# Attention, experts and linear transformer on one core: two reordered passes, and expert stages with four up banks and one down bank

## Chip, cores and metric

One Trainium2 chip, one of its cores. The metric is the device time of one execution in microseconds (us), the median of several runs. All data are float32 at the kernel's edges. Engine names: TensorE (PE), VectorE (DVE), ScalarE (ACT), GpSimd (POOL) and SyncE (SP), which issues the DMAs.

## The reference

Eight sequences of 512 tokens by 128 channels pass through four stages: attention `a`, experts `ffn`, transformer `b`, experts `ffn` again.

```
# attention: 16 heads of 64, chunks of 128
SK = jnp.cumsum(ok, axis=2) + SK_state[:, :, None]      # ok = kk (x) vk, per token
norm = jnp.sqrt(jnp.sum(SK * SK, axis=(-2, -1), keepdims=True)) + 1e-08
y = jnp.einsum('bhni,bhnji->bhnj', q, SKn)              # the query, later rotated
scores = jnp.einsum('bhqd,bhkd->bhqk', Qr, Kr) * scale  # causal softmax follows
return out @ w_out + b_out

# experts: 16, the 8 best of each token, and one shared
scores = jax.nn.sigmoid(gates.astype(jnp.float32))
h = jax.nn.silu(hg) * hu
y = jnp.einsum('bsed,bse->bsd', ye, combine)            # plus the shared expert

# transformer: 6 layers, 16 heads of 8, causal linear attention in chunks of 128
scores = jnp.einsum('bhcim,bhcjm->bhcij', Qc, Kc)       # masked
num = jnp.einsum('bhcij,bhcjd->bhcid', scores, Vc) + jnp.einsum('bhcim,bhcmd->bhcid', Qc, kv_pre)
h1 = _layer_norm(out + a, g1[l], be1[l])
out = _layer_norm(h1 + y, g2[l], be2[l])
```

## The kernel before

One program runs on every engine, and nothing schedules it at run time: each engine works through a list written out by hand and waits on semaphores. A PSUM bank has a semaphore `filled`, raised by TensorE, and one `emptied`, raised by the engine that reads it out; a step that fills a bank waits (`free`) until the last reader is done, and a reader waits (`full`, `ready`) for the fill.

**Attention (0 to about 1360 us).** 8 pairs of heads by 8 sequences give 64 slots; a slot overlaps the start of one sequence with the end of the one before it. TensorE's order in a slot is `AttentionPlan.SLOT`, ScalarE's is `ACT`, VectorE's `DVE`, GpSimd's `POOL`. The steps of TensorE that matter here:
- P0 to P3 (L457): projections, of tokens split in a rounded part `x_hi` and a remainder `x_lo`, both made by GpSimd (L400, L403) in the slot before.
- Yi, Yj (L475) and Ys (L563): the output of the cumulated state for the query. All three add into one pair of banks, and the first of Yj and the first of Ys wait until TensorE's own work before them is complete (`a_y_intra`). ScalarE copies the result out (`a_y_own`, L684).
- inc (L575): sums of the state's norm, from VectorE's product (L769) and scan (L772).
- S0 to S3 (L599, L603): scores of the four tiles of 128 queries, T0 to T3 (L618) the turned probabilities, which ScalarE copies to SBUF (L692), W0 to W3 (L632) their product with the values.

**Transformer (1709 to 3050 us).** 6 layers by 8 sequences, 48 slots, with one order for TensorE, SP and GpSimd (`TransformerPlan.SLOT`) and others for ScalarE (`ACT`) and VectorE (`DVE`); `LEAD`, `FIRST`, `TAIL` and `END` are the slots at the start and end of a run or layer. `turn` (L1146) transposes the tokens of the slot's sequence, ScalarE copies them out as `oT` (L1307), and `project` (L1156) multiplies them with the weights. `att` (L1236) turns the attention output of the sequence before, which VectorE divides last in its step `nums` (L1504). `S0` and `S1` (L1100) are the scores of the two halves, read by VectorE into `t_mixed` (L1484), `A0` and `A1` (L1120, L1124) their product with the values. `h1` (L1252) turns the first layer norm's result. In layer 0 the tokens have to be normalised first; for later sequences GpSimd's `power` and VectorE's `second_part` (L1386) and `first_part` (L1370 to L1377) do it as part of the step S1.

**Experts (1360 to 1703 us and 3050 to 3399 us).** 8 groups, a sequence each, by 17 experts (i = 0 is the shared one). For each expert TensorE issues three gate products (L1703, bank `ps_g`), three up products (`ps_u`, three banks) and, BEHIND = 3 experts later, three down products (L1716) that add into `ps_y` (two banks, one a group). Between up and down lie silu on ScalarE (L1813), the product with the routing shares on GpSimd (L1849), the product with up on VectorE (L1965), and the split of the result in `h_hi` (ScalarE, L1798) and `h_lo` (VectorE, L1941), of which there are three each. The next up product into a bank waits for `h_lo` of three experts before. When a group is done ScalarE copies `ps_y` out (`copy_y`, L1791), TensorE turns it back (`back`, L1724) into the same bank, and VectorE adds it to x (`add`, L1933). The routing of later groups is spread over the experts by the table `at`: `turn` of the tokens (L1672), `route` (L1684), `turn_shares` (L1696), all through the bank `ps_t`.

## Time and profile before

| | us |
|---|---|
| median of 3 runs | 3400.91 (3398.37 to 3407.23) |
| the profiled execution | 3400.49, its span 3398.7 |
| attention, TensorE busy | 1278.08 of the first 1380 |
| experts, first pass | 313.01 of 350 |
| transformer | 1200.07 of 1320 |
| experts, second pass | 311.00 of 349 |

How to read the rows below. The windows view gives for each stretch its start and end, its length, and for each engine the busy time and instructions; PEclk is the clock granted to TensorE as a share of full speed. The timeline gives start, duration, engine, line, operation, output <- inputs, shapes and how many instructions are joined in the row; in brackets stands the idle time just before, with what ended it. "issue" there means that the engine waited for nothing that the profile shows. Matmuls are pipelined: a row's span holds the tail of its last one, so that the next row can start before it ends, and distances between starts are the surer measure. The waits view gives engine, tile and line, the engine and tile waited for, and then the time in all, the number of waits and the longest. PEld is TensorE's weight load, which runs beside its matmuls.

### The profile page before, as it was taken

The numbers are of one execution on the slowest core, as the hardware profiler recorded it, in microseconds if no ns is written. First come the engines' busy times: TensorE is split into PE (matmuls) and PEld (weight loads), VectorE is DVE, ScalarE is ACT, GpSimd is POOL, SyncE is SP. The second block draws the span as 40 slices with busy tenths as digits, with TensorE's granted clock in tenths as the row PEclk, the third lists the DMA queues.
The fourth block names the chain that finished last, engine by engine and source line by source line (L and its number), as shares of the span: only waits on it lengthen the run. The fifth ranks groups of instructions, "written<-read, shape, count | busy, mean of one in ns | idle before, by whom it ended". The sixth has DMA issues, their size and how long they took to land. (4 is left out here: it accounts for less than half of the span.)

```text
span 3398.7 us, 125252 instructions
## 1 busy us (share of the span) xinstructions
PE 3102.2 (91%) x53104; PEld 2312.0 (68%) x53104; DVE 2502.3 (74%) x6181; ACT 1960.1 (58%) x4062; POOL 1294.2 (38%) x1036
## 2 busy tenths in 40 slices
PE   7999999999999998799968999999999999967999
PEld 5777777777777776577736666666666666645777
DVE  6767776767676776777658888888888888847776
ACT  4666666666666666566544555555555555525665
POOL 4433333333333333355523333333333333334555
PEclk9999999999999999899989999999999999988999
DMA  3000000000000000233310000000000000002343
GB/s 112 27 32 29 34 30 30 29 32 27 32 27 32 27 30 24 82 110 110 100 33 3 3 18 3 4 17 3 18 3 12 9 3 3 3 1 88 116 121 101
DMA packets 75973, 129.36 MB, mean 38 GB/s; under 512 B 11424, under 2 KB 21152, under 8 KB 75040
## 3 DMA queue, kind: packets, MB, share of 16 engines
q1 hardware_dynamic: 75424, 121.36, 10.9%
q8 instruction: 428, 7.01, 0.8%
q14 instruction: 121, 0.99, 0.1%
HBM read 85.15 MB, written 2.62 MB: 26 GB/s over the span
## 5 line engine op out<-in xcount | busy, mean ns | idle before, releaser
L704 ACT ACTIVATE a_prob<-a_s,a_shift,a_scale 128x128 f32<-128x128 f32 (+3 forms) x512 | 312.3, 614 | 242.3 <-DVE a_shift L801 232.3
L1849 POOL TENSOR_TENSOR ffn_weighed<-ffn_silu,ffn_shares 128x512 f32<-128x512 f32 x256 | 333.4, 1305 | 263.4 <-ACT ffn_silu L1813 241.3
L798 DVE TENSOR_REDUCE a_neg_max<-a_s 128x2 f32<-128x256 f32 (+3 forms) x256 | 209.1, 817 | 282.5 <-PE a_s L603 282.4
L420 POOL TENSOR_TENSOR a_k_sin<-a_k_swap,sin_swap 128x512 f32<-128x512 f32 x64 | 85.3, 1332 | 752.2 <-DMA a_k_swap<-a_k_own 752.2
L1032 POOL TENSOR_TENSOR t_rstd<-t_var_eps,minus_half 128x4 f32<-128x4 f32 x96 | 97.8, 1018 | 671.2 <-DVE t_var_eps L1422 671.2
L1965 DVE TENSOR_TENSOR ffn_ps_u<-ffn_weighed,ffn_ps_u 128x512 f32<-128x512 f32 x256 | 177.5, 693 | 154.6 <-POOL ffn_weighed L1849 152.3
L1337 ACT COPY t_num<-t_n 128x512 f32<-128x512 f32 x96 | 56.3, 586 | 402.8 <-PE t_n L1124 402.3
L1484 DVE TENSOR_TENSOR t_mixed<-t_s,upto 128x512 f32<-128x512 f32 x384 | 237.8, 681 | 10.6 <-PE t_s L1100 10.6
L1813 ACT ACTIVATE ffn_silu<-ffn_ps_g 128x512 f32<-128x512 f32 x272 | 163.6, 602 | 126.9 <-PE ffn_ps_g L1703 110.8
L692 ACT COPY a_probT<-a_t 128x128 f32<-128x128 f32 (+3 forms) x512 | 194.2, 434 | 65.0 <-PE a_t L618 62.4
L1798 ACT CAST ffn_h_hi<-ffn_ps_u 128x512 fp32r<-128x512 f32 x272 | 159.4, 586 | 124.5 <-DVE ffn_ps_u L1965 119.6
L599 PE MATMUL a_s<-a_keys,a_query 64*128 64x128 f32 (+3 forms) x1024 | 205.3, 478 | 4.1 <-ACT a_prob L704 4.1
L1124 PE MATMUL t_n<-t_mixed,t_v_pad 128*32 128x64 f32 x6144 | 183.4, 221 | 8.2 <-DVE t_mixed L1484 5.1
L632 PE MATMUL a_z<-a_probT,a_tok 128*64 128x128 f32 x2560 | 187.1, 285 | 2.7 <-ACT a_probT L692 2.7
L1941 DVE TENSOR_TENSOR ffn_h_lo<-ffn_ps_u,ffn_h_hi 128x512 fp32r<-128x512 f32 x272 | 185.8, 683 | 0.5 <-ACT ffn_h_hi L1798 0.5
L1266 PE MATMUL t_w<-t_w,t_hid 128*128 128x128 f32 x1536 | 184.2, 278 | 2.1 <-DVE t_hid L1523 2.1
L1266 PEld LDWEIGHTS t_w<-t_w,t_hid 128*128 128x128 f32 x1536 | 175.1, 192 | 11.6 <-issue 11.6
L1042 POOL TENSOR_TENSOR t_scaled<-t_xn,t_rows 128x512 f32<-128x512 f32 x96 | 122.3, 1274 | 141.9 <-DVE t_xn L1429 141.9
L1124 PEld LDWEIGHTS t_n<-t_mixed,t_v_pad 128*32 128x32 f32 x6144 | 142.5, 110 | 48.2 <-issue 45.1
L1429 DVE TENSOR_SCALAR t_xn<-t_o_bias,t_mean_var,t_rstd 128x128 f32<-128x128 f32 x384 | 118.9, 371 | 55.5 <-POOL t_rstd L1032 55.5
L1453 DVE COPY t_v_pad<-t_v_tok 64x256 f32<-64x256 f32 x192 | 155.4, 810 | 5.6 <-PE t_n L1124 3.6
L1120 PE MATMUL t_n<-t_phi_q,t_kv 128*32 128x64 f32 x5376 | 159.0, 220 | 0.0
(233 smaller groups left out, 8930.7 us busy)
## 6 DMA issues: line engine op xcount, KB each, us to landing
ffn_shares<-ffn_spread SPq DMA_DIRECT2D x256, 256.0 KB, 3.2
a_k_swap<-a_k_own SPq DMA_DIRECT2D x128, 128.0 KB, 2.3
a_y_swap<-a_y_own SPq DMA_DIRECT2D x128, 128.0 KB, 2.0
staged<-in_pairs SPq DMA_DIRECT2D x8, 384.0 KB, 3.5
t_next<-in_t_w SPq DMA_DIRECT2D x12, 256.0 KB
t_next_rows<-in_t_rows SPq DMA_DIRECT2D x6, 448.0 KB
x<-in_x SPq DMA_DIRECT2D x8, 256.0 KB, 5.8
out<-x SPq DMA_DIRECT2D x8, 256.0 KB, 3.8
```

The lines of the kernel that those rows point to most:

```text
L599: nc.tensor.matmul(ps[f"s{h}"][:, 0:(c + 1) * P], query[slot.parity][rows(1 - h), own], keys[slot.parity][rows(1 - h), 0:(c + 1) * P], sta ...
L632: t = nc.tensor.matmul(ps["z"][rows(h), c * P:(c + 1) * P], values[:, j, P + h * HD:P + (h + 1) * HD], probT[c % 2][:, h, j * P:(j + 1) * ...
L692: nc.scalar.copy(probT[c % 2][:, :, 0:(c + 1) * P] .rearrange("p h (j s n) -> p h j s n", s=2, n=HD)[:, :, :, half, :], ps[f"t{half}"][:, ...
L704: nc.scalar.activation(prob[c % 2][h][:, 0:(c + 1) * P], ps[f"s{h}"][:, 0:(c + 1) * P], ACT.Exp, bias=shift[:, k:k + 1], scale=scale[slot. ...
L798: nc.vector.tensor_reduce(neg_max[:, two], ps_s[:, :, 0:(c + 1) * P], AX.X, ALU.max, negate=True).then_inc(s["negs"], 1)
L1124: mm = nc.tensor.matmul(ps[bank][strip(r), at], v_pad[:, u, 4 * t + r, :, :].rearrange("p h n -> p (h n)"), mixed[t][r // 2 * 2 + u % 2][: ...
L1266: t = nc.tensor.matmul(ps["w1"][:, chunk(c)], hid[f][:, chunk(c)], w_2[:, f, :], start=f == 0, stop=f == FT - 1)
L1484: nc.vector.tensor_tensor(mixed[t_][r][:], ps[f"s{r}"][:].rearrange("p (u h n) -> p u h n", u=TILES, h=2), mem["upto"][:].unsqueeze(1).uns ...
L1813: nc.scalar.activation(silu[n % 2][:], ps_g[n % 2][:], ACT.Silu).then_inc(silu_done, 1)
L1849: nc.gpsimd.tensor_tensor(weighed[n % 2][:], silu[n % 2][:], shares[k % RING][:], ALU.mult).then_inc(weighed_done, 1)
L1941: nc.vector.tensor_tensor(h_lo[n % 3][:], ps_u[n % 3][:], h_hi[n % 3][:].bitcast(F32), ALU.subtract).then_inc(lo_done, 1)
L1965: nc.vector.tensor_tensor(ps_u[n % 3][:], (weighed if i else silu)[n % 2][:], ps_u[n % 3][:], ALU.mult).then_inc(hid_done, 1)
```

## The change

In attention TensorE's order from St on changes from `T1 Yi Yj Ys S3 W0 T2 inc W1 W2` to `Yi T1 Yj W0 Ys S3 T2 W1 inc W2`, and ScalarE's from `Ys T1` to `T1 Ys`. TensorE at the end of a slot before (a_t are T1 and T2, a_z are W0, W1 and W2):

```order
L540 MATMUL a_a<-a_tok 64x64 x8
L618 MATMUL a_t<-ident,a_prob_0 128x64 [waits a_emptied_s0,a_emptied_t1,a_emptied_t0]
L618 MATMUL a_t<-ident,a_prob_0 128x64 x3
L618 MATMUL a_t<-ident,a_prob_1 128x64 [waits a_emptied_s1]
L618 MATMUL a_t<-ident,a_prob_1 128x64 x3
L475 MATMUL a_a<-a_lin,a_tok 64x64 [waits a_emptied_a1,a_emptied_a0]
L475 MATMUL a_a<-a_lin,a_tok 64x64 x15
L475 MATMUL a_a<-a_lin,a_tok 64x64 [waits a_y_intra]
L475 MATMUL a_a<-a_lin,a_tok 64x64 x15
L563 MATMUL a_a<-a_qv,a_state 64x64 [waits a_emptied_a2,a_y_intra]
```

and now:

```order
L540 MATMUL a_a<-a_tok 64x64 x8
L475 MATMUL a_a<-a_lin,a_tok 64x64 [waits a_emptied_a1,a_emptied_a0]
L475 MATMUL a_a<-a_lin,a_tok 64x64 x15
L618 MATMUL a_t<-ident,a_prob_0 128x64 [waits a_emptied_s0,a_emptied_t1,a_emptied_t0]
L618 MATMUL a_t<-ident,a_prob_0 128x64 x3
L618 MATMUL a_t<-ident,a_prob_1 128x64 [waits a_emptied_s1]
L618 MATMUL a_t<-ident,a_prob_1 128x64 x3
L475 MATMUL a_a<-a_lin,a_tok 64x64 [waits a_y_intra]
L475 MATMUL a_a<-a_lin,a_tok 64x64 x15
L632 MATMUL a_z<-a_probT,a_tok 64x128 [waits a_emptied_z,a_emptied_t1,a_emptied_t0]
L632 MATMUL a_z<-a_probT,a_tok 64x128
L563 MATMUL a_a<-a_qv,a_state 64x64 [waits a_emptied_a2,a_y_intra]
```

T1 now stands between the halves of L475 and W0 ahead of L563; by the new list W1 also stands ahead of inc, with W2 alone behind it.

In the transformer S1 goes from the end of a slot to behind `turn` of the next one, on TensorE and on VectorE, and `turn` and `project` swap the banks w0 and w1. In layer 0 `power`, `second_part` and `first_part` go with S0 instead of S1. TensorE at a border between slots of a later layer, before:

```order
L1124 MATMUL t_n<-t_mixed_3,t_v_pad 32x64 x2
L1100 MATMUL t_s<-t_qz,t_phi_k 64x128 [waits t_emptied_s2,t_emptied_s3,t_emptied_s1,t_emptied_s0]
L1100 MATMUL t_s<-t_qz,t_phi_k 64x128 x31
L1146 MATMUL t_w<-ident,o 128x128 [waits t_emptied_w0,t_o_new]
L1146 MATMUL t_w<-ident,o 128x128 x3
L1236 MATMUL t_n<-ident,t_att 128x128 [waits t_emptied_n0,t_emptied_n1,t_emptied_w0]
```

and now:

```order
L1124 MATMUL t_n<-t_mixed_3,t_v_pad 32x64 x2
L1146 MATMUL t_w<-ident,o 128x128 [waits t_emptied_w1,t_o_new]
L1146 MATMUL t_w<-ident,o 128x128 x3
L1100 MATMUL t_s<-t_qz,t_phi_k 64x128 [waits t_emptied_s3,t_emptied_s2,t_emptied_s0,t_emptied_s1]
L1100 MATMUL t_s<-t_qz,t_phi_k 64x128 x31
L1235 MATMUL t_n<-ident,t_att 128x128 [waits t_emptied_n0,t_emptied_n1,t_emptied_w0]
```

The turn of the tokens (L1146) is issued ahead of the scores S1 (L1100); att (L1236, now L1235) still follows.

In the expert stages there are four up banks, four `h_hi` and `h_lo`, and down follows four experts behind. `ps_y` is one bank, so the first down of a group waits until the last group's result is copied out. `back` turns into `ps_t`, so it, `turn` and `turn_shares` wait for each other's readers. ScalarE's queue at the start of a middle group, before and now (ffn_yT is copy_y; L1813 and L1798 are L1822 and L1805 now):

```order
L1813 ACTIVATE ffn_silu<-ffn_ps_g 128x512
L1798 CAST ffn_h_hi<-ffn_ps_u 128x512
L1813 ACTIVATE ffn_silu<-ffn_ps_g 128x512
L1798 CAST ffn_h_hi<-ffn_ps_u 128x512
L1791 COPY ffn_yT<-ffn_ps_y 128x512
```

and now:

```order
L1822 ACTIVATE ffn_silu<-ffn_ps_g 128x512
L1805 CAST ffn_h_hi<-ffn_ps_u 128x512
L1798 COPY ffn_yT<-ffn_ps_y 128x512
L1822 ACTIVATE ffn_silu<-ffn_ps_g 128x512
L1805 CAST ffn_h_hi<-ffn_ps_u 128x512
```

The copy stands one silu and one h_hi earlier, at the start of i = 4 instead of its end.

```diff
-    SLOT = ("P0 T3 S0 P1 W3 inv P2 S1 L outs T0 P3 weights S2 Xn St T1 Yi Yj Ys S3 W0 T2 inc W1 W2").split()
+    SLOT = ("P0 T3 S0 P1 W3 inv P2 S1 L outs T0 P3 weights S2 Xn St Yi T1 Yj W0 Ys S3 T2 W1 inc W2").split()
-    ACT = "P0 T3 S0 P1 P2 inv S1 T0 P3 N S2 Ys T1 T2 S3".split()
+    ACT = "P0 T3 S0 P1 P2 inv S1 T0 P3 N S2 T1 Ys T2 S3".split()
...
-    SLOT = ("turn att project values Wo mapq A1 mapk h1 keys weights F1 sums S0 F2 nums A0 S1").split()
+    SLOT = ("turn S1 att project values Wo mapq A1 mapk h1 keys weights F1 sums S0 F2 nums A0").split()
-    DVE = "values Wo Wo_norm keys weights F1 sums S0 F2 nums F2_norm S1".split()
+    DVE = "S1 values Wo Wo_norm keys weights F1 sums S0 F2 nums F2_norm".split()
-    FILLS = dict(weights="", turn="w0", project="w1 w0", values="n1", mapq="s0 s1", mapk="s2 s3", keys="w0 w1", sums="w0",
+    FILLS = dict(weights="", turn="w1", project="w0 w1", values="n1", mapq="s0 s1", mapk="s2 s3", keys="w0 w1", sums="w0",
...
-                    if step == "S1" and slot.of("in") + 3 < B:
+                    if step == "S0" and slot.of("in") + 3 < B:
                         power(slot.of("in") + 3)
...
-                        if t_ == 1 and slot.of("in") + 2 < B:
+                        if t_ == 0 and slot.of("in") + 2 < B:
                             second_part(slot.of("in") + 2)
-                        if t_ == 1 and slot.of("in") + 3 < B:
+                        if t_ == 0 and slot.of("in") + 3 < B:
                             first_part(slot.of("in") + 3)
...
-        BEHIND = 3
+        BEHIND = 4
+        UPS = 4
...
-        ps_u = [bank(f"ps_u{i}") for i in range(3)]
-        ps_y = [bank(f"ps_y{i}") for i in range(2)]
+        ps_u = [bank(f"ps_u{i}") for i in range(UPS)]
+        ps_y = bank("ps_y")
...
-                at = dict(stats=-2, aggr=-1, power=0, xn=1, turn=5, copy=6, low=7, route=9, scores=16, choose=17,
+                at = dict(stats=-2, aggr=-1, power=0, xn=1, turn=9, copy=10, low=11, route=12, scores=16, choose=17,
...
-                        pe.wait_ge(score_done, g)
-                        pe.wait_ge(comb_done, g if g <= first + 2 else g - 1)
+                        pe.wait_ge(comb_done, g)
...
-                    pe.wait_ge(x_hi_done, g + 2 if first + 2 <= g < last - 1 else g + 1)
+                    if g >= first + 2:
+                        pe.wait_ge(group_done, g - 1)
...
-                    if i == 0 and g >= 2:
-                        pe.wait_ge(group_done, g - 1)
+                    if i == 0 and g >= 1:
+                        pe.wait_ge(yT_done, g)
...
                     pe.wait_ge(yT_done, g + 1)
+                    if g + 2 < last:
+                        pe.wait_ge(score_done, g + 3)
+                    else:
+                        pe.wait_ge(comb_done, last)
+                    if g > first:
+                        pe.wait_ge(group_done, g)
...
+                    if first < g < last and i == BEHIND:
+                        copy_y(g - 1)
...
-                    if first < g < last and i == 4:
-                        copy_y(g - 1)
```

## Rows read from the trace of the kernel before

**Rows 1.** Windows: the first three stages, TensorE, PEld, VectorE, ScalarE, GpSimd

```profile
0.00:1380.00 1380.00, 1278.08 (x23895) 975.38 (x23896) 958.40 (x2217) 851.95 (x2207) 483.81 (x344) 0.98 0.10 34
1380.00:1730.00 350.00, 313.01 (x1626) 241.82 (x1624) 247.45 (x548) 205.38 (x350) 182.62 (x148) 0.97 0.32 101
1730.00:3050.00 1320.00, 1200.07 (x26008) 852.67 (x26008) 1050.62 (x2855) 702.48 (x1167) 447.70 (x404) 0.98 0.03 8
```

**Rows 2.** Timeline of TensorE, end of an attention slot: Yi, Yj, Ys, W0, T2, inc

```profile
941.25 0.69 PE L475 MATMUL a_a<-a_lin,a_tok 64*64 64x64 f32 x32
942.12 0.69 PE L475 MATMUL a_a<-a_lin,a_tok 64*64 64x64 f32 x32 [0.18 <-PE a_a L475]
942.94 1.16 PE L563 MATMUL a_a<-a_qv,a_state 64*64 64x64 f32 x64
...
945.17 0.44 PE L632 MATMUL a_z<-a_probT,a_tok 128*64 128x128 f32 x4
945.54 0.59 PE L618 MATMUL a_t<-ident,a_prob 64*128 64x64 f32 x12
946.47 0.43 PE L575 MATMUL a_a<-twos_own,a_zk_upto 128*32 128x2 f32 x32 [0.33 <-DVE a_zk_upto L772]
946.83 1.31 PE L632 MATMUL a_z<-a_probT,a_tok 128*64 128x128 f32 x20
948.07 0.50 PE L457 MATMUL a_a<-a_x_hi,a_w_hi 128*128 128x512 f32 x1
...
951.91 0.55 PE L632 MATMUL a_z<-a_probT,a_tok 128*64 128x128 f32 x6
```

**Rows 3.** Timeline of VectorE, GpSimd and ScalarE in the same slot

```profile
944.98 1.43 DVE L772 TENSOR_TENSOR_SCAN a_zk_upto<-ones,a_zk 128x512 f32<-128x512 f32 x1
...
945.48 2.01 POOL L403 TENSOR_TENSOR a_x_lo<-xT,a_x_hi 128x512 fp32r<-128x512 f32 x1
...
950.40 1.08 ACT L692 COPY a_probT<-a_t 128x512 f32<-128x512 f32 x2
```

**Rows 4.** Waits in the attention stage, 0 to 1360 us

```profile
PE a_a L575 <- DVE a_zk_upto L772: 41.3, 62, 3.0
...
PEld a_a L457 <- POOL a_x_lo L403: 11.9, 24, 3.2
```

**Rows 5.** Timeline of TensorE and VectorE at a quiet border of transformer slots

```profile
2361.25 0.63 PE L1236 MATMUL t_n<-ident,t_att 128*128 128x128 f32 x4 [0.23 <-issue]
...
2360.72 0.42 DVE L1504 TENSOR_TENSOR t_att<-t_n,t_inv 128x256 f32<-128x256 f32 x1
```

**Rows 6.** Timeline of TensorE at a border where S1 stops

```profile
2045.62 0.47 PE L1100 MATMUL t_s<-t_qz,t_phi_k 32*64 32x128 f32 x15 [1.22 <-issue]
2046.03 0.66 PE L1146 MATMUL t_w<-ident,o 128*128 128x128 f32 x4
2046.52 0.60 PE L1236 MATMUL t_n<-ident,t_att 128*128 128x128 f32 x4
2047.36 1.98 PE L1156 MATMUL t_w<-t_oT,t_w_in 128*128 128x512 f32 x4 [0.24 <-ACT t_oT L1307]
```

**Rows 7.** Waits in the transformer: S1 (1740 to 3040 us), h1 (1700 to 2130 us)

```profile
PE t_s L1100 <- issue: 30.0, 68, 1.3
...
PE t_n L1252 <- DVE t_xn L1429: 8.4, 4, 2.8
```

**Rows 8.** Windows: one group of the first expert stage

```profile
1506.12:1544.75 38.63, 38.11 (x199) 29.77 (x197) 29.50 (x68) 24.09 (x42) 21.98 (x18) 1.00 0.36 111
```

**Rows 9.** Waits of TensorE in the first expert stage

```profile
PE ffn_ps_u L1703 <- DVE ffn_h_lo L1941: 17.0, 15, 6.5
```

**Rows 10.** Timeline of the group from 1544.75: turn_shares, copy_y, add

```profile
1563.67 0.60 PE L1696 MATMUL ffn_ps_t<-ident,ffn_combine 128*16 128x128 f32 x4
...
1556.75 0.59 ACT L1791 COPY ffn_yT<-ffn_ps_y 128x512 f32<-128x512 f32 x1
...
1563.89 0.68 DVE L1933 TENSOR_TENSOR x<-x,ffn_ps_y 128x512 f32<-128x512 f32 x1
```

More of the change, by code:

```diff
@@ L829 @@
     NORMS, NORMED = [], 0
-    SLOT = ("turn att project values Wo mapq A1 mapk h1 keys weights F1 sums S0 F2 nums A0 S1").split()
-    LEAD = "turn project values mapq mapk keys sums S0 A0 S1".split()
-    FIRST = "turn project values mapq A1 mapk keys weights sums S0 nums A0 S1".split()
-    TAIL = "att Wo A1 h1 F1 F2 nums".split()
+    SLOT = ("turn S1 att project values Wo mapq A1 mapk h1 keys weights F1 sums S0 F2 nums A0").split()
+    LEAD = "turn project values mapq mapk keys sums S0 A0".split()
+    FIRST = "turn S1 project values mapq A1 mapk keys weights sums S0 nums A0".split()
+    TAIL = "S1 att Wo A1 h1 F1 F2 nums".split()
     END = "att Wo h1 F1 F2".split()
     ACT = "turn att project mapq A1 mapk h1 keys qz weights F1 A0".split()
-    DVE = "values Wo Wo_norm keys weights F1 sums S0 F2 nums F2_norm S1".split()
+    DVE = "S1 values Wo Wo_norm keys weights F1 sums S0 F2 nums F2_norm".split()
     WITH = dict(Wo_norm="Wo", F2_norm="F2", qz="mapq")
-    FILLS = dict(weights="", turn="w0", project="w1 w0", values="n1", mapq="s0 s1", mapk="s2 s3", keys="w0 w1", sums="w0",
+    FILLS = dict(weights="", turn="w1", project="w0 w1", values="n1", mapq="s0 s1", mapk="s2 s3", keys="w0 w1", sums="w0",
                  S0="s0 s1 s2 s3", S1="s0 s1 s2 s3", A0="n0", A1="n1",
@@ L1113, in attend @@
                     for r in range(4):
-                        wait_free(pe, f"s{r}", slot, "A0" if t == 0 else slot.steps[0])
+                        wait_free(pe, f"s{r}", slot, "A0" if t == 0 else "Wo" if "Wo" in slot.steps else "mapq")
                     pe.nop(nofuse=True)
@@ L1152, in body @@
                             pe.nop(nofuse=True)
-                        ready("w0", "turn")
-                        for bank, n in (("w1", 0), ("w0", 1)):
+                        ready("w1", "turn")
+                        for bank, n in (("w0", 0), ("w1", 1)):
                             free(bank)
@@ L1166, in body @@
                         j = ("mapq", "mapk").index(step)
-                        ready(("w1", "w0")[j], "project")
+                        ready(("w0", "w1")[j], "project")
                         for t_, bank in enumerate((("s0", "s1"), ("s2", "s3"))[j]):
@@ L1304, in body @@
                     if step == "turn":
-                        full("w0")
-                        nc.scalar.copy(oT[:], ps["w0"][:]).then_inc(emptied["w0"], 1)
+                        full("w1")
+                        nc.scalar.copy(oT[:], ps["w1"][:]).then_inc(emptied["w1"], 1)
                     elif step == "project":
-                        for j, bank in enumerate(("w1", "w0")):
+                        for j, bank in enumerate(("w0", "w1")):
                             full(bank)
@@ L1582, in moe_block @@
         weighed = [sb(f"weighed{i}", [P, SEQ]) for i in range(2)]
-        h_hi = [sb(f"h_hi{i}", [P, SEQ], F32R) for i in range(3)]
-        h_lo = [sb(f"h_lo{i}", [P, SEQ], F32R) for i in range(3)]
+        h_hi = [sb(f"h_hi{i}", [P, SEQ], F32R) for i in range(UPS)]
+        h_lo = [sb(f"h_lo{i}", [P, SEQ], F32R) for i in range(UPS)]
         yT = sb("yT", [P, SEQ])
         ps_g = [bank(f"ps_g{i}") for i in range(2)]
-        ps_u = [bank(f"ps_u{i}") for i in range(3)]
-        ps_y = [bank(f"ps_y{i}") for i in range(2)]
+        ps_u = [bank(f"ps_u{i}") for i in range(UPS)]
+        ps_y = bank("ps_y")
         ps_t = bank("ps_t")
@@ L1937, in low @@
                     dve.wait_ge(hi_done, n + 1)
-                    if n >= 3:
-                        dve.wait_ge(down_done, n - 2)
+                    if n >= UPS:
+                        dve.wait_ge(down_done, n - UPS + 1)
                     dve.nop(nofuse=True)
-                    nc.vector.tensor_tensor(h_lo[n % 3][:], ps_u[n % 3][:], h_hi[n % 3][:].bitcast(F32),
+                    nc.vector.tensor_tensor(h_lo[n % UPS][:], ps_u[n % UPS][:], h_hi[n % UPS][:].bitcast(F32),
                                             ALU.subtract).then_inc(lo_done, 1)
```

30 lines of the change are left out of this document (15 added, 15 removed).

## The prediction

> **What bounds the kernel now.** I read the windows by stage first. TensorE is busy for 1278 of the first 1380 us, 313 of the next 350 and 1200 of the 1320 us of the transformer [rows 1]; every other engine has slack of a quarter or more in each. So time can only come out of TensorE's gaps, or out of the order in which it does its work when another engine's result decides its next step. I then read its waits in the attention, its timeline in one slot with the engines that feed it, the same in the transformer, and last one expert group.
>
> **Attention: what it costs now.** A slot is one of 64 (8 head pairs by 8 sequences, about 20 us each). TensorE's next slot begins with P0, at 948.07 in the slot that I read [rows 2]. Four rows decide that time. Yj begins 0.87 us after Yi though its 32 matmuls issue in 0.62 (0.69 less the tail), since it waits for Yi's last result: 0.25 lost. Ys begins 0.82 after Yj, 0.20 lost in the same way. The increment (inc, L575) waits 0.33 for the scan on VectorE, which ends at 946.41 [rows 2, 3]; and twenty matmuls of W1 and W2, 1.24 us from start to start, stand behind inc and ahead of P0 [rows 2]. The wait of inc stands in 62 slots and sums to 41.3 us [rows 4].
>
> **Attention: the change.** Between Yi and Yj stands T1 now, between Yj and Ys stands W0. Both self-waits are filled: 0.25 + 0.20 = 0.45. But W0 (945.54 − 945.17 = 0.37 us) stood behind Ys before, so Ys starts only 0.45 − 0.37 = 0.08 earlier, and with it zk, the scan and inc. The gain is behind inc: W1's eight matmuls go ahead of it, into the 0.33 us of waiting and before, and 8 × 1.24/20 = 0.50 us leave the stretch between inc and P0. P0 by this path: 948.07 − 0.08 − 0.50 = 947.49. The other limit on P0 is GpSimd's x_lo, begun at 945.48 and 2.01 long, so ending at 947.49 [rows 3]: both meet there, and P0 gains about 0.53. What is late next is W3 of the following slot. It needs ScalarE's copies of T3, which end at 950.40 + 1.08 = 951.48, while TensorE would ask for them at 951.91 − 0.53 = 951.38 [rows 3]. ScalarE's queue comes forward only by Ys's 0.08 or not at all, so I take 0.09 off: 0.44 us in such a slot.
> How many slots are such? 24 wait for x_lo already [rows 4]; GpSimd sets their pace and nothing in the change makes it faster, so they gain 0. Seven slots change the head pair and wait up to 3.0 us for the scan [rows 4], with the weights' work on VectorE ahead of it; there only the 0.50 behind inc counts. 33 remain: 33 × 0.44 = 14.5, and 7 × 0.5 = 3.5. Sum **−18 us**. Bounds: nothing at all, if W3 or P0 is held by the copies or by x_lo in every slot, and 57 × 0.53 = −30, if GpSimd comes forward too, since its keys wait for VectorE. I take −18, since it rests on a slot read row by row.
> On ScalarE y_own's copy goes behind T1's copies, and y_own feeds the query, which is needed well after P0; no charge.
>
> **Transformer: what it costs now.** 48 slots in two kinds. In a quiet one nothing of S1 is waited for: att starts at 2361.25 because VectorE's last division ends at 2361.14 [rows 5]. In the other kind S1 stops in mid-stream: 15 of its 64 matmuls start at 2045.62 after 1.22 us in which TensorE waits for "issue", that is for nothing that the profile shows [rows 6]. All such waits of S1 sum to 30.0 us [rows 7], and 22 of them are over one microsecond (22 × 1.22 = 27). They recur at every 256th instruction of TensorE's queue, where that falls in S1 and the 256 before it are mostly the short ones of A0 and S1, so I read them as instruction code that comes too late: a block that takes a fixed time to come, whatever is issued meanwhile. The clock does not fall with it: att's four matmuls span 0.60 us behind the stop and 0.63 in the quiet slot [rows 5, 6].
> The Trainium skill, "Runtime: NRT & Kernel Launch", section "Instruction fetch mechanics", says that TensorE's code comes in blocks of 256 instructions, each fetched while the one before it runs, and that this is hidden by the pace of issue. The 256 agrees with where the waits lie; the hiding doesn't, by the 1.22 us [rows 6]. If it held, the 30 us would have another cause and would stay, which is the third rival below.
>
> **Transformer: the change.** S1 is issued behind turn. If the code comes at the same time as before, the 0.49 us of turn (2046.52 − 2046.03) are issued before the stop instead of behind it, and the stop is shorter by that [rows 6]. Project also waited for ScalarE's copy of turn's result: it begins at 2047.36, while att's four transposes, like the four of turn, take 0.49, so it could have begun at 2047.01: 0.35 lost [rows 6]. With turn ahead of S1 the copy is long done. 0.49 + 0.35 = 0.84, and 22 × 0.84 = **−18 us**. Two instructions less stand before each S1 boundary, and the count of TensorE's queue gives four more slots in which a block ends at S1's first instructions; at half a microsecond each that is **+2**. In quiet slots att is held by VectorE's division and not by S1, and gains 0.
> S1's result on VectorE (t_mixed of keys' second half) goes from the end of one slot to the start of the next, in the same rotation; it is needed first by A1, behind Wo, six steps later, and costs nothing.
> In layer 0 the norm work of later sequences on VectorE (second_part and first_part) moves from behind S1 to behind S0, and so ahead of nums, which att waits for. Now it stands ahead of the chain of h1, which waits 8.4 us for VectorE's xn in four of these slots [rows 7]; that goes, and with it the half clock that follows such waits, some 3 us: −11. Moved, the same work delays att in the same slots, by as much as it does h1 now: +8. I take **−3**, with −11 and +8 as ends.
> Transformer: −18 + 2 − 3 = **−19**, from 0 to −31.
>
> **FFN.** A group of 17 experts takes 38.63 us with TensorE busy for 38.11 [rows 8]. What it loses is in the up products, which wait for h_lo to free one of three banks: 17.0 us in 15 waits of the first pass, of which one of 6.5 and one of 2.9 lie in the first group [rows 9]. With the short restarts behind each of these waits, the experts from 2 to 4 lose 1.4 us in a middle group, by their start times. A fourth bank removes that. Two waits take their place. First, down of expert 0 (one bank for y now) must wait until ScalarE has copied the last group's y out. Walking the queues with the durations of the trace, TensorE asks 9.7 us into the group, and the copy (0.59 long, 12.0 us into the group now [rows 10]) ends at 10.8 at best, as it stands behind h_hi of expert 2: +1.1. Second, turn_shares waits for the add of the last group (same bank now). It starts 18.9 us into the group, the add 19.1 and ends at 19.8 [rows 8, 10]. After the change, with back and add as early as they can be, TensorE asks at 18.4 and the add ends at 19.3: +0.9, in the five groups in which a routing turn follows. So five groups of a pass: −1.4 + 1.1 + 0.9 + 0.1 for one more restart = +0.7, +3.5 a pass; the last two groups +0.3; the first, whose two long waits the fourth bank shortens, −1. About **+3 a pass, +6** in all. Bounds: −8 a pass if both waits find their work done, +12 if each costs a full microsecond more.
>
> **Sum** against the profiled run (3400.5 us with 3398.7 of span, 0.4 below the median of 3400.9): −18 − 19 + 6 = −31, so 3400.9 − 31 = **3370 us**.
>
> **The rivals.**
> Both reorderings bring nothing (no change): x_lo, 0.05 before P0 by my own sum, holds P0 in all slots, and the stop follows S1 whole. Against it: 33 slots show no wait for x_lo. The attention keeps the −3 of its pair changes and the transformer the −3 of layer 0, with +6 that gives 3401. Chance 0.12.
> The expert stages lose nothing: copy and add come earlier than my walk has it, and the fourth bank gives its 1.4 us in 12 groups: 1.4 × 12 = −17 instead of +6, so 3347. For it: ScalarE and GpSimd idle there. Against it: the copy waits behind h_hi by the written order. Chance 0.10.
> The stop is no matter of code, but of S1 itself, and moves with it: only the 0.35 in a part of the slots and the −3 of layer 0 are left, −6 instead of −19: 3383. Chance 0.15.
> Slower: the waits of down and turn_shares on ScalarE and VectorE feed on each other. While TensorE stands, the next gate product is late, so silu, the product with the shares, h_hi and h_lo are late by as much, and the fourth bank is used up by the delay. From 2.6 us a group in 14 groups on (37 us) this eats the −37 of the other stages; at 4 us, 3400.9 − 37 + 56 = 3420. Against it: VectorE is busy for three quarters of a group and catches up. Chance 0.12.
>
> **How the numbers follow.** My forecast has 0.51, with 3356 to 3387 as its own range. A measurement of this kernel tells 0.3% (10 us) from no change. Faster by more: 0.51 + 0.10 + 0.15 − 0.01 = 0.75; within: 0.12 + 0.01; slower: 0.12. The range leaves out the slower case and the far end of the fast one: 3343 to 3403.
>
> **What would show it.** P3 to P0 shorter by 0.4 to 0.5 in slots without a wait for x_lo, and the wait of inc down from 41.3. In the transformer the waits of S1 for issue near 15 us rather than 30, turn ahead of them, and no wait of project for oT. In the FFN no wait for h_lo in the up products from the second group on, a wait for yT at the first down and one for the add at turn_shares, each near 1 us, and groups of 39.3. I am wrong if groups pass 40, if more S1 than 26 stop, or if T3, W3 or P1 in attention wait for ScalarE by more than P0 gains.

## The result and the profile after

The changed kernel takes 3389.6 us (median of 10 runs, 3384.5 to 3391.6) against 3402.9 for the kernel before in the same comparison: a ratio of 0.9959, with a 95% interval of 0.9948 to 0.9970. It is faster by 13 us where 31 were forecast. The profiled executions differ by 11.9 us of span (3398.7 and 3386.8). By TensorE's first and last matmul of each stage in the two timelines:

| stage | before | after | difference | forecast |
|---|---|---|---|---|
| attention | 1355.2 | 1350.8 | −4.4 | −18 |
| experts, first pass | 330.4 | 338.1 | +7.7 | +3 |
| transformer | 1340.9 | 1319.5 | −21.4 | −19 |
| experts, second pass | 331.5 | 337.5 | +6.0 | +3 |

The attention is short by 13.6 us of what was forecast, the expert stages cost 7.7 more, and the transformer comes out near its sum, though not by the terms of that sum. Attention slots are called fast or late below: in a late one GpSimd's k_sin, and with it x_lo, comes later than usual and holds TensorE's P0.

An attention slot of the changed kernel that is one of its fast ones, TensorE's timeline (compare [rows 2]):

```profile
916.86 0.63 PE L475 MATMUL a_a<-a_lin,a_tok 64*64 64x64 f32 x30
917.43 0.46 PE L618 MATMUL a_t<-ident,a_prob 64*128 64x64 f32 x8
917.82 0.69 PE L475 MATMUL a_a<-a_lin,a_tok 64*64 64x64 f32 x32
918.44 0.44 PE L632 MATMUL a_z<-a_probT,a_tok 128*64 128x128 f32 x4
918.81 1.16 PE L563 MATMUL a_a<-a_qv,a_state 64*64 64x64 f32 x64
...
922.58 0.43 PE L575 MATMUL a_a<-twos_own,a_zk_upto 128*32 128x2 f32 x32 [0.47 <-DVE a_zk_upto L772]
922.94 0.88 PE L632 MATMUL a_z<-a_probT,a_tok 128*64 128x128 f32 x12
923.75 0.50 PE L457 MATMUL a_a<-a_x_hi,a_w_hi 128*128 128x512 f32 x1
```

and VectorE's scan and GpSimd's two steps beside it (compare [rows 3]):

```profile
920.86 1.66 DVE L772 TENSOR_TENSOR_SCAN a_zk_upto<-ones,a_zk 128x512 f32<-128x512 f32 x1
...
920.83 0.61 POOL L400 CAST a_x_hi<-xT 128x512 fp32r<-128x512 f32 x1
921.59 2.00 POOL L403 TENSOR_TENSOR a_x_lo<-xT,a_x_hi 128x512 fp32r<-128x512 f32 x1
```

The two waits of TensorE for itself are gone and P0 follows inc by 1.17 us instead of 1.60. But the scan takes 1.66 us, not 1.43. It starts when x_hi has just begun on GpSimd and runs beside it for 0.58 us; in the kernel before x_hi was further on, and they met for 0.36 us (x_hi of the slot of [rows 3], GpSimd's timeline of before):

```profile
944.73 0.61 POOL L400 CAST a_x_hi<-xT 128x512 fp32r<-128x512 f32 x1
```

So inc waits 0.47, longer than before. The waits of the attention stage:

```profile
PEld a_a L575 <- DVE a_zk_upto L772: 61.4, 64, 3.4
...
PE a_a L575 <- DVE a_zk_upto L772: 45.7, 59, 3.1
```

TensorE's own rose from 41.3 [rows 4]; I had said that it would fall. In a slot that changes the head pair the scan starts just behind x_lo and takes 2.32 us, as it does in six of these seven slots, before and after (VectorE's and GpSimd's timelines):

```profile
836.85 2.32 DVE L772 TENSOR_TENSOR_SCAN a_zk_upto<-ones,a_zk 128x512 f32<-128x512 f32 x1
836.83 1.26 POOL L403 TENSOR_TENSOR a_x_lo<-xT,a_x_hi 128x512 fp32r<-128x512 f32 x1
```

The next slot, from 923.75 on, is a late one. Its GpSimd timeline:

```profile
938.57 1.28 POOL L420 TENSOR_TENSOR a_k_sin<-a_k_swap,sin_swap 128x512 f32<-128x512 f32 x1 [12.55 <-DMA a_k_swap<-a_k_own]
940.01 1.28 POOL L424 TENSOR_TENSOR a_keys<-a_k_cos,a_k_sin 128x512 f32<-128x512 f32 x1 [0.17 <-POOL a_k_sin L420]
941.23 1.54 POOL L400 CAST a_x_hi<-xT 128x512 fp32r<-128x512 f32 x1
942.92 1.27 POOL L403 TENSOR_TENSOR a_x_lo<-xT,a_x_hi 128x512 fp32r<-128x512 f32 x1
```

P3 of this slot begins at 933.11. k_sin starts 5.46 us after it instead of 4.33 (917.66 in the slot before), because the DMA k_swap, which it waits for, lands late; x_hi takes 1.54 instead of 0.61, x_lo ends at 944.19 and P0 begins at 944.24, 11.13 after P3 instead of 10.42. SP's timeline shows the two halves of k_swap in this slot, the second one issued in 1.72 us instead of 0.60:

```profile
934.73 0.46 SPq L354 DMA_DIRECT2D a_k_swap<-a_k_own  x1
935.23 1.72 SPq L355 DMA_DIRECT2D a_k_swap<-a_k_own  x1
```

and the DMA view of 935.0 to 935.8 shows what moved there, one piece of 16 KB of instruction code with k_swap landing 3.2 us after its issue (the same stretch of the slot before, 915.2 to 916.0, has no code in it, and a landing after 2.0):

```profile
q8 instruction: 1, 0.02, 9.2%
...
a_k_swap<-a_k_own SPq DMA_DIRECT2D x2, 128.0 KB, 3.2
```

Laid beside each other over all slots, the DMA records of code and the starts of k_sin agree: in 30 of 62 slots of the changed kernel a piece of TensorE's code begins to load 1.9 to 2.8 us after P3, and k_sin is late by more than 0.4 us in all 30 and in one of the other 32; in the kernel before it is 28, all 28, and none of the other 34. Where the piece begins ahead of P3, k_sin is late by 0.04 us in the mean, where it begins 1.9 to 2.8 us after P3, by 1.02.

**Transformer.** A quiet border, and one with a stop, of TensorE's timeline after the change (compare [rows 5, 6]):

```profile
2008.12 0.66 PE L1146 MATMUL t_w<-ident,o 128*128 128x128 f32 x4
2008.71 1.21 PE L1100 MATMUL t_s<-t_qz,t_phi_k 32*64 32x128 f32 x64
2010.14 0.63 PE L1235 MATMUL t_n<-ident,t_att 128*128 128x128 f32 x4 [0.23 <-issue]
...
1981.24 0.46 PE L1100 MATMUL t_s<-t_qz,t_phi_k 32*64 32x128 f32 x12
1982.17 1.09 PE L1100 MATMUL t_s<-t_qz,t_phi_k 32*64 32x128 f32 x52 [0.47 <-issue]
1983.19 0.66 PE L1235 MATMUL t_n<-ident,t_att 128*128 128x128 f32 x4
```

The stop is 0.47 us where it was 1.22, project follows att without a wait, and the quiet border still waits 0.23 for VectorE's division. The waits, of the later layers (2000 to 3030 us):

```profile
PE t_n L1251 <- DVE t_xn L1428: 22.6, 12, 7.1
PE t_s L1100 <- issue: 16.0, 53, 1.1
```

Over the stage S1's waits for issue fell from 30.0 [rows 7] to 19.1. The starts of matmuls within S1 show 22 stops of more than 0.4 us before, 26.5 us in all, and 16 after, 12.2 in all (with five more of 0.3 to 0.4). Each of these 38 stops ends 1.2 to 1.6 us after a piece of TensorE's code has landed, and all at the same place of its recorded instructions counted by 256. But h1 waits in 12 places of the later layers; before there were 7 (17.1 us). The new ones lie in the slot in which the weights change. VectorE's timeline in one of them:

```profile
1983.58 0.42 DVE L1406 COPY t_w<-t_next 128x512 f32<-128x512 f32 x1
1983.92 0.42 DVE L1407 COPY t_w<-t_next 128x512 f32<-128x512 f32 x1
1984.44 2.48 DVE L1483 TENSOR_TENSOR t_mixed<-t_s,upto 128x512 f32<-128x512 f32 x4
1986.85 0.68 DVE L1440 TENSOR_TENSOR t_v_tok<-t_n,t_bv 128x512 f32<-128x512 f32 x1
...
1993.19 1.38 DVE L1428 TENSOR_SCALAR t_xn<-t_o_bias,t_mean_var,t_rstd 128x128 f32<-128x128 f32 x4 [1.13 <-POOL t_rstd L1032]
```

S1's product, 2.48 us, stands there now behind the copies of the weights and ahead of the chain to h1. Five such slots are 1.1 to 2.9 us longer than before. That the product is the cause is read from this order; no run took it away in these slots alone. In layer 0 the seven slots take 190.2 us instead of 204.3.

**Experts.** Windows of two middle groups (compare [rows 8]), and TensorE's waits in the first pass:

```profile
1466.02:1505.71 39.69, 37.64 (x199) 29.91 (x197) 29.20 (x68) 24.12 (x42) 21.45 (x18) 1.00 0.34 107
1505.71:1545.41 39.70, 37.65 (x198) 29.91 (x197) 29.11 (x68) 24.07 (x42) 22.04 (x18) 1.00 0.36 108
```

```profile
PE ffn_ps_y L1716 <- issue: 6.6, 6, 1.9
PE ffn_ps_t L1696 <- DVE x L1940: 5.9, 6, 1.0
PE ffn_ps_u L1703 <- DVE ffn_h_lo L1948: 5.3, 2, 4.1
```

The up products wait twice, in the first group, and no more (17.0 us in 15 waits before [rows 9]). In their place stand one wait a group at the first down, and one at turn_shares. Timeline of the group from 1505.71, TensorE, ScalarE, VectorE (compare [rows 10]):

```profile
1516.65 0.47 PE L1716 MATMUL ffn_ps_y<-ffn_h_hi,ffn_down_hi 128*128 128x512 f32 x1 [1.08 <-issue]
...
1525.24 0.60 PE L1696 MATMUL ffn_ps_t<-ident,ffn_combine 128*16 128x128 f32 x4 [0.97 <-DVE x L1940]
...
1515.96 0.59 ACT L1798 COPY ffn_yT<-ffn_ps_y 128x512 f32<-128x512 f32 x1
...
1524.31 0.68 DVE L1940 TENSOR_TENSOR x<-x,ffn_ps_t 128x512 f32<-128x512 f32 x1
```

The copy ends 10.84 us into the group and the add 19.28, where my walk had put them at 10.8 and 19.3.

### The profile page after: what moved, and what is told of

Same layout as the page of the kernel before. It is cut to its first block and busy times, and to the rows that moved or that the text cites. A ratio compares the mean times of both kernels' runs of the same rounds, so it can differ in the third digit from the quotient of the medians.

```text
span 3386.8 us, 125214 instructions
## 1 busy us (share of the span) xinstructions
PE 3092.1 (91%) x53104; PEld 2309.6 (68%) x53104; DVE 2501.3 (74%) x6181; ACT 1954.9 (58%) x4062; POOL 1297.8 (38%) x1036
## 5 line engine op out<-in xcount | busy, mean ns | idle before, releaser
L1822 ACT ACTIVATE ffn_silu<-ffn_ps_g 128x512 f32<-128x512 f32 x272 | 163.8, 602 | 144.6 <-PE ffn_ps_g L1703 142.8
L1805 ACT CAST ffn_h_hi<-ffn_ps_u 128x512 fp32r<-128x512 f32 x272 | 159.6, 587 | 122.0 <-DVE ffn_ps_u L1972 115.6
L632 PE MATMUL a_z<-a_probT,a_tok 128*64 128x128 f32 x2560 | 200.5, 287 | 3.5 <-ACT a_probT L692 3.3
```

The source lines that it names most:

```text
L632: t = nc.tensor.matmul(ps["z"][rows(h), c * P:(c + 1) * P], values[:, j, P + h * HD:P + (h + 1) * HD], probT[c % 2][:, h, j * P:(j + 1) * ...
L1822: nc.scalar.activation(silu[n % 2][:], ps_g[n % 2][:], ACT.Silu).then_inc(silu_done, 1)
```

## The experiments

The column of late slots counts, of 62, those in which a piece of code starts to load 1.9 to 2.8 us after P3; stages are in us, from the one profiled execution, and the ratios are to the kernel before on the same chip (one chip for e1 to e4, another for e5 to e12). Late slots are known for the profiled executions alone, and the other executions of a run can lie more than 10 us away, so what a part of the change is worth is read from the stages and not from two medians.

| run | what | median us | ratio (95%) | attention | late slots | transformer | middle expert group |
|---|---|---|---|---|---|---|---|
| before | | 3402.9 | | 1355.2 | 28 | 1340.9 | 38.6 |
| after | | 3389.6 | 0.9959 (0.9948 to 0.9970) | 1350.8 | 30 | 1319.5 | 39.7 |
| e1 | both passes, old experts | 3362.9 | 0.9885 (0.9869 to 0.9902) | 1350.5 | 31 | 1318.2 | 38.6 |
| e2 | same program as e1 | 3366.8 | 0.9884 (0.9859 to 0.9909) | 1349.4 | 31 | 1321.8 | 38.6 |
| e3 | same program as e1 | 3363.3 | 0.9882 (0.9862 to 0.9903) | 1336.4 | 6 | 1320.8 | 38.6 |
| e4 | after, two expert steps moved | 3349.8 | 0.9844 (0.9828 to 0.9861) | 1336.4 | 6 | 1321.0 | 37.8 |
| e5 | e1, code moved half a piece | 3407.2 | 1.0024 (1.0014 to 1.0033) | 1356.4 | 0 | 1320.8 | 38.6 |
| e6 | e1, x_lo early | 3319.5 | 0.9769 (0.9750 to 0.9788) | 1293.0 | 7 | 1318.1 | 38.6 |
| e7 | before, x_lo early | 3373.7 | 0.9927 (0.9908 to 0.9946) | 1324.2 | 4 | 1342.2 | 38.6 |
| e8 | e4 and e6 together | 3305.8 | 0.9720 (0.9700 to 0.9740) | 1295.6 | 5 | 1320.9 | 37.8 |
| e9 | after, once more | 3384.8 | 0.9942 (0.9926 to 0.9959) | 1338.6 | 8 | 1321.1 | 39.7 |
| e10 | attention order alone | 3396.7 | 0.9984 (0.9972 to 0.9997) | 1349.3 | 29 | 1341.6 | 38.6 |
| e11 | transformer order alone | 3379.8 | 0.9929 (0.9912 to 0.9945) | 1354.2 | 11 | 1321.2 | 38.6 |
| e12 | e1, layer 0's norms with S1 | 3388.4 | 0.9952 (0.9935 to 0.9968) | 1351.3 | 29 | 1327.5 | 38.6 |

**e1: the passes without the expert change.** The expert stage keeps three up banks, two down banks and its table:

```diff
-        BEHIND = 4
-        UPS = 4
+        BEHIND = 3
...
```

> Both reordered passes, with the expert stages of the kernel before (three up banks, two down banks). If the two new waits of the expert stages cost what their rows show in the changed kernel (groups of 39.7 us instead of 38.6, 42.2 instead of 39.6), this is about 13 us faster than the changed kernel: near 3376 us, expert groups of 38.6 us again, attention and transformer stages as in the changed kernel (1351 and 1320 us). Rival: the expert stages' loss comes from a later start of their loads, or the gain of the transformer depends on them; then it stays near 3389 us.

The expert groups are back at 38.6 and the two expert passes together 13.4 us shorter than after; attention and transformer are as in the changed kernel. The profiled execution took 3373.9, as expected, the other three 3362 to 3363, so that the median is 13 us below what I expected. The expert change costs 13 to 14 us by the stages, with many late slots or few (e9); in the profiled executions of e1, e2 and e3 it is the attention that varies.

**e2, e3: meant to shift the code, in truth e1 again.** A loop of empty instructions ahead of TensorE's attention program and one behind it (32 and 224 in e2, 128 and 128 in e3); none of them reached it, and the traces of e1, e2 and e3 hold the same 109574 instructions of TensorE:

```diff
+                for _ in range(32):
+                    pe.nop(nofuse=True)
```

> As e1_both, with 32 empty instructions put ahead of TensorE's attention program and 224 behind it; nothing else moves. Theory code: an attention slot (768 of TensorE's instructions, three times 256) is slow where a 16 KB piece of TensorE's code is loaded from 2.1 to 2.5 us after P3, beside the two DMAs of k_swap; moved by 32 instructions the piece is loaded at another moment in all 64 slots, so the slow slots (P3 to P0 of 11.0 us or more) fall from some 35 to under 12 and the attention stage is 10 to 15 us shorter than in e1_both, near 3363 us. Theory order: the slots are slow because GpSimd and VectorE meet otherwise in the new order; then their number stays within 5 of e1_both and the time within 4 us.

> As e1_both, with 128 empty instructions ahead of TensorE's attention program and 128 behind it. Theory code: the share of slow slots changes, up or down, as the 16 KB pieces are loaded elsewhere in the slot (beside Yi rather than St): under 15 or over 50 of 64, not near 35; time from 3360 to 3385. Theory order: as e1_both within 4 us.

As tests of where the code lies they are void. As more executions of one program they say something that I hadn't asked: 31, 31 and 6 late slots, attention of 1350.5, 1349.4 and 1336.4 us, and single executions from 3353.5 to 3376.7. Which slots are late is not in the program's text alone. Nor do late slots account for all of the spread: e3's profiled execution, with 6 of them, took 3363.1, and another one 3354.5, of which there is no trace.

**e5: code moved for real.** 128 waits that are already satisfied ahead of TensorE's program (and as many behind the attention, so that later stages keep their place):

```diff
+                for _ in range(128):
+                    pe.wait_ge(mem["ident_loaded"], 16)
+                    pe.nop(nofuse=True)
```

> As e1_both, with 128 semaphore waits that are already satisfied put ahead of TensorE's program and 128 behind its attention part (the empty instructions of e2 and e3 did not reach the program, so that e1, e2 and e3 are one program run three times). Theory code: a slot's 768 instructions put a border of a 256-instruction piece right at St in every slot; half a piece further on the loads start elsewhere in the slot, so the three moments seen so far (0.8 us before P3, 1.3 and 2.3 behind it) move, and with them the share of slots with a late k_swap (31, 31 and 6 of 62 in three looks at one program). The rival: loads start when the DMA engines let them, at the same three moments as before.

The moments move: the pieces begin around −1.8 and 4.3 us from P3 (−2.6 to −1.3 and 4.0 to 4.9) instead of −0.8, 1.3 and 2.3, and no slot of 62 has a late k_swap by code. So the place of the 256-instruction borders in the slot sets when code loads, as the theory says. It gains nothing: VectorE now waits for the other swap, which no row of e1's waits shows, and P0 to P3 grew from 9.3 to 9.9 us. So e5 shows where the pieces load, and not what a kernel without late slots takes. VectorE's waits:

```profile
DVE a_y_sin L788 <- DMA a_y_swap<-a_y_own: 26.9, 47, 1.2
```

The added waits themselves cost 7.8 us ahead of the attention and 10.3 behind it, 18 of the 27.5 us between the profiled executions of e5 and e1 (3401.4 and 3373.9); 6 more are the attention's.

e5 also tells which step of GpSimd lengthens the scan. In this slot x_hi ends just after the scan has begun, and all of the scan's later part lies beside x_lo:

```profile
60.81 1.23 DVE L778 TENSOR_TENSOR_SCAN a_zk_upto<-ones,a_zk 128x512 f32<-128x512 f32 x1
...
60.36 0.61 POOL L403 CAST a_x_hi<-xT 128x512 fp32r<-128x512 f32 x1
61.11 2.00 POOL L406 TENSOR_TENSOR a_x_lo<-xT,a_x_hi 128x512 fp32r<-128x512 f32 x1
```

The scan takes 1.23 us and x_lo, begun second, 2.00. It is the one that starts second that gets longer: x_lo behind the scan 2.00 for 1.26, x_hi behind the scan 1.54 for 0.61 (in the late slot above), the scan behind x_hi 1.43 to 1.66, and behind x_lo, at the changes of pair, 2.32.

**e6, e7: x_lo out of the way.** GpSimd makes x_hi and x_lo of the next slot as soon as P3 has read the old ones, ahead of k_sin:

```diff
-    POOL = "X N P3 weights Xn inc".split()
+    POOL = "X N Xn P3 weights inc".split()
```

> As e1_both, with GpSimd's x_hi and x_lo (step Xn) ahead of its k_sin and keys (step P3) instead of behind them. Theory: P0 waits for x_lo in the slots with a late k_swap (P3 to P0 11.1 us instead of 10.4); with x_lo done before k_swap lands no slot is held, all take 19.7 us (head pair changes aside), and the attention stage is 1332 us or less, 4 us below the best look at e1_both and 18 below the worst: median near 3350, spread under 6 us. Rival: keys or the product behind the scan then end as late, and hold S0 of the next slot or x_lo meets other work on VectorE: the stage stays at 1340 or more.

> The kernel before with that one edit (Xn ahead of P3 on GpSimd), nothing else. In its order twenty matmuls stand between inc and P0, so that P3 to P0 takes 10.86 even where x_lo is early: the 24 to 36 slots at 11.1 go to 10.86, a gain of 0.26 each, 6 to 9 us: near 3394. If the gain is as large as that of e6 over e1 (15 us), the order of St to W2 is not what sets the fast slot.

e6 lies 43 us below e1 by the medians and 39 by the two ratios, and its attention lies 39 us below the 1332 that I expected, and 57.5 below e1's. The timeline of a slot in e6, TensorE, VectorE, GpSimd:

```profile
924.53 0.43 PE L575 MATMUL a_a<-twos_own,a_zk_upto 128*32 128x2 f32 x32
924.95 0.88 PE L632 MATMUL a_z<-a_probT,a_tok 128*64 128x128 f32 x12
925.76 0.50 PE L457 MATMUL a_a<-a_x_hi,a_w_hi 128*128 128x512 f32 x1
...
923.25 1.22 DVE L772 TENSOR_TENSOR_SCAN a_zk_upto<-ones,a_zk 128x512 f32<-128x512 f32 x1
...
918.27 1.26 POOL L403 TENSOR_TENSOR a_x_lo<-xT,a_x_hi 128x512 fp32r<-128x512 f32 x1
```

x_lo is ready 6 us ahead of P0, takes 1.26 us instead of 2.00, and the scan takes 1.22 instead of 1.66: neither stands in the other's way. About half of the 57.5 us lies in the 42 ordinary slots behind the eighth (28 us); 20 lie in the slots that change the pair and the ones behind them. There the scan takes 1.22 instead of 2.32, and TensorE's granted clock, which falls to 0.5 (1.2 of 2.4 GHz) behind the long waits of inc, stood there for 7 us in sum where it did for 31 in e1. P3 to P0 is 10.04. The wait of inc is down to 18.2 us in the stage:

```profile
PE a_a L575 <- DVE a_zk_upto L772: 18.2, 23, 2.2
```

e7 gained 25 us (6 to 9 expected), most of it in slots that change the pair (21.2 us instead of 22.9), the ones behind them, and the late ones; P3 to P0 in its fast slots goes from 10.86 to 10.76. My 6 to 9 had counted the late slots alone. Between e7 and e6 lies the worth of the attention's new order with x_lo out of the way: 1324.2 − 1293.0 = 31 us of attention. In the kernel as it was changed the same order gave 4.4 to 17.

The Trainium skill, "SBUF — State Buffer", section "Who interferes with whom", says that a VectorE instruction with two inputs in SBUF contends with a GpSimd instruction that reads SBUF, since its second input comes through the read interface that the two share. The scan reads two tiles in SBUF, and the traces agree: 1.66 us where it starts beside x_hi and 1.22 alone, and x_lo 2.00 where it starts beside the scan and 1.26 alone.

**e4: the experts' two waits.** On ScalarE copy_y goes behind silu of i = 3, ahead of h_hi of expert 2, and turn_shares with its copy goes one expert on:

```diff
-                    if first < g < last and i == BEHIND:
-                        copy_y(g - 1)
+                    if first < g < last and i == BEHIND - 1:
+                        copy_y(g - 1)
...
-                          turn_shares=24, copy_shares=25)
+                          turn_shares=25, copy_shares=26)
```

(the first is behind the silu instead of ahead of it).

> The changed kernel, with ScalarE's copy of the last group's y moved from the start of i = 4 to behind silu of i = 3 (ahead of h_hi of expert 2), and turn_shares and copy_shares one expert later (25 and 26 instead of 24 and 25). Theory: the two waits that replaced the waits for h_lo (1.3 us at the first down, 1.1 at turn_shares) are a matter of their place. With both gone a middle group takes 37.3 to 37.6 us instead of 39.7 and the kernel 2.2 us times 12 groups less: near 3363 us. Rival: the copy ahead of h_hi delays the chain of h_hi and h_lo, which then is waited for at the down products: groups of 38.5 or more, 3375 us or more.

A middle group in its first pass:

```profile
1445.00:1482.80 37.80, 37.44 (x199) 30.00 (x198) 28.61 (x68) 23.90 (x42) 21.75 (x17) 1.00 0.36 113
```

37.8 us, 1.9 less than after and 0.8 less than before, and 13.5 and 11.7 us less than after over the two passes. That is 0.2 us above the groups that I expected; the kernel came out 13 us below the 3363, since its attention had 6 late slots and was 14.4 us shorter than in after. The four banks were worth something all along; what they gained went to two waits that were a matter of place.

**e8: all that helped.** The changed kernel with the edits of e4 and e6.

> The changed kernel with the two moves of e4 in the expert stages and the one of e6 in attention. Sum of the parts: 3349.8 of e4 with attention at 1332 instead of 1336 us: 3345, and no execution above 3350. If the parts disturb each other, above 3350.

3305.8 us, 93 below the kernel before in the same comparison. My sum had started from 1332 for the attention and was beaten by e6's 1293.

**e9: the changed kernel again.**

> The changed kernel once more, beside the next ones on one chip. Its attention program is that of e1 and e4, whose slots with a late k_swap numbered 31 of 62 in e1's look and 6 in e4's. Theory: that number differs from execution to execution and by nothing in the program; then this kernel's times, near 3389 before, spread as e1's did (3362 to 3374), and its median here lies at 3376 to 3389. If it stays within 2 us of 3389 the number is the program's own.

Its four executions took 3378.1 to 3389.9, with a median inside what I expected, and the profiled one had 8 late slots and an attention of 1338.6. The two profiled executions of the changed kernel fit the theory: 3378.1 with 8 late slots, 3388.5 with 30. The gain over the kernel before was 20 us in this comparison (0.9942) and 14 in the first (0.9959).

**e10, e11: one pass at a time.**

```diff
-    SLOT = ("P0 T3 S0 P1 W3 inv P2 S1 L outs T0 P3 weights S2 Xn St T1 Yi Yj Ys S3 W0 T2 inc W1 W2").split()
+    SLOT = ("P0 T3 S0 P1 W3 inv P2 S1 L outs T0 P3 weights S2 Xn St Yi T1 Yj W0 Ys S3 T2 W1 inc W2").split()
...
-    ACT = "P0 T3 S0 P1 P2 inv S1 T0 P3 N S2 Ys T1 T2 S3".split()
+    ACT = "P0 T3 S0 P1 P2 inv S1 T0 P3 N S2 T1 Ys T2 S3".split()
```

That is e10; e11 has the transformer's part of the change and nothing else.

> The kernel before with the attention order alone. By the slots of the changed kernel (fast ones 19.9 us instead of 20.2, late ones 20.45 as before) the attention stage is 5 us shorter with many late slots and 18 with few: 3383 to 3396. If the gain of the transformer had been needed for it, or the other way round, it would be outside.

> The kernel before with the transformer's order alone: transformer stage 1319 to 1320 us instead of 1341, the other stages as before, so near 3380. Of the 21 us, 14 in the seven slots of layer 0 and 7 in the rest.

Alone the attention's order gives 6 us (ratio 0.9984), 0.7 beyond the slow end of what I expected (3396.7), with 29 late slots in the profiled execution; the transformer's alone gives 24, of which 20 in its stage, 13 of them in layer 0. e11 also has the old attention order with only 11 late slots: 1354.2 us, 1.0 less than with 28. In the old order a late slot costs 0.2 us (20.42 and 20.18 in the mean); in the new one it costs 0.6 (20.46 and 19.87). Twenty matmuls stood behind inc in the old order and twelve do now, so less of x_lo's lateness is hidden.

**e12: layer 0.** The norm work of later sequences goes back to S1, at the distance that it had:

```diff
-                        if t_ == 0 and slot.of("in") + 2 < B:
-                            second_part(slot.of("in") + 2)
+                        if t_ == 1 and slot.of("in") + 1 < B:
+                            second_part(slot.of("in") + 1)
...
```

and so for first_part and power.

> As e1_both, but the norm work of later sequences (second_part, first_part, power) stays with S1, which now opens a slot, for the same sequences at the same distance. Theory: the 14 us of layer 0 come from taking this work out of the way of h1's chain, not from S1's place; then the seven slots of layer 0 are 8 to 14 us longer than in e1, h1 waits for xn in them again (8 us), and the later layers don't change. Rival: the 14 us come with S1's new place; then layer 0 stays within 3 us of e1's 190.

Seven slots of layer 0 take 198.6 us, 7.9 more than in e1, at the low end of what I expected, and TensorE's waits from 1700 to 1900 us have the old row again:

```profile
PE t_n L1251 <- DVE t_xn L1428: 7.7, 3, 2.8
```

So 8 of layer 0's 14 us come from where the norm work stands, and the other 6 from the rest of the transformer's edit, of which S1's own move is the main part.

## Why the prediction was wrong

The step that failed is the count and the price of attention's fast slots: "33 remain: 33 × 0.44 = 14.5". The 0.44 was 0.53 for P0 less 0.09 for W3 behind it. P3 to P0 fell from 10.86 to 10.42, by 0.44 and not 0.53, and P0 to P3 grew by 0.14 (9.26 to 9.40) and not 0.09, of which 0.11 lies in T3 and S0 in the slot from 923.75 on (925.34 to 926.45; before 949.66 to 950.66), ahead of what W3 needs; the reason stays open. A fast slot gained 0.31 in the mean (20.18 to 19.87), and there were 23 of them in the profiled execution, not 33 (pair changes, the slots behind them and the first five aside). 23 × 0.31 = 7.1. Seven pair changes gave 0.45 each, near the 0.5 forecast, the slots behind them took 1.7 back in all, and 21 of these 44 ordinary slots were late where 17 were. The 62 slots between the first and the last are 6.9 us shorter; the first and the last took 2.5 of that. At the changes of pair the granted clock stood at 0.5 for 31 us in sum where it was 24; what this cost was not separated.

Behind that stands what I saw and did not follow. My own sum had both limits, inc and x_lo, meet at 947.49. GpSimd's steps x_hi and x_lo stood in the way of both. The scan got longer by 0.23 us for starting closer behind the start of x_hi, and each slot in which x_lo is late lost the whole gain. I took the 24 waits for x_lo as fixed. They are set in most slots by when code loads beside k_swap, and the number of late slots goes from 6 to 31 in executions of one program. With few of them the change gives about the −18 that was forecast (e3, e4 and e9: 1336 to 1339, −17 to −19 of 1355), but by other terms: some 40 fast ordinary slots at 0.35 each, and not 33 at 0.44. In the execution that was profiled there were 30 late slots.

"x_lo … nothing in the change makes it faster, so they gain 0" held: late slots take 20.46 us, 20.42 before. The rival in which x_lo holds P0 everywhere has −3 for the attention and was the nearest in number, but not in mechanism, since 23 ordinary slots were not held.

In the transformer the sum came out (−21.4 for −19) by luck, by misses that cancel. "22 × 0.84 = −18" and "+2": the stops fell from 26.5 to 12.2 us and project no longer waits, as forecast, but slots from the eighth on gained only 8.4 in all. "S1's result on VectorE … costs nothing" is the step that failed there: in the slot that changes the weights its 2.48 us now stand ahead of h1's chain, at 1.1 to 2.9 us in five slots. And layer 0, for which I took −3 between −11 and +8, gave −14, beyond that end; 8 of it are the norm work (e12).

In the expert stages the mechanism was right, both waits at their places to within 0.1 us, but a middle group cost 1.07 and not 0.7. I had −1.4 + 1.1 + 0.9 + 0.1; the two places cost 1.30 and 1.13 from start to start (3.38 − 2.08 at i = 4; 3.57 − 2.08 − 0.36 of its own at i = 7), since the matmuls behind each wait restart slowly, and I had counted one restart of two. The second group of a pass cost 2.6, where I had 0.7: its first down is held 2.35 us (4.43 − 2.08); that ScalarE comes late out of the first group is my reading and was not tested. The first group, for which I had −1, came out 0.2 longer.

What was right: the direction; the self-waits of Yi, Yj and Ys filled; that stops of S1 shrink, by about 0.44 each for the 0.49 forecast, and end with a piece of code just landed, which sets aside the rival in which they belong to S1 and move with it unchanged (16 of over 0.4 us were left, where I had 26); that the fourth bank ends the waits for h_lo; and that its gain goes to copy_y and the add. No slower case came near.

## What to carry to other kernels

When two limits on the same instruction come out equal in a walk, take the second one away in an experiment, or in the plan, before counting the gain on the first: here one word moved in GpSimd's list was worth some 40 us on top of the reordering and 25 without it, and with it the attention's reordering was worth 31. When a work item moves across a slot's border, walk the rare slots too (a change of weights, the first layer), and not only the common one. A shared bank adds a wait at each of its readers; look for where in the other engines' lists the release can be issued earlier, or the reader later: two such moves turned a middle group from 1.1 us longer than before into 0.8 shorter.
